# A two-layer megakernel on eight cores: score products over 64 rows, the second layernorm moved behind the down projection, eight residual buffers

**Profiler page.** How to read it: one execution, slowest core, us unless ns; L and a number is a source line. 1 busy time by engine, 2 the same in 40 slices (tenths; PEclk the granted TensorE clock), 3 DMA queues, 4 the chain that set the end, 5 groups by cost and what they waited for, 6 DMA issues and landing times.

```text
span 4159.1 us, 53724 instructions; the slowest of 8 cores (4116.3 to 4159.1 us)
## 1 busy us (share of the span) xinstructions
PE 3448.1 (83%) x17784; PEld 1453.0 (35%) x17784; DVE 2149.5 (52%) x3027; ACT 1727.9 (42%) x2620; POOL 347.7 (8%) x226
## 2 busy tenths in 40 slices
PE   1887989889997788789483798889996889879998
PEld 1421222212223333444231345434442345434444
DVE  6677676765664588831442667712121566722132
ACT  4655666767661333310430656341110655441010
POOL 2001111111120122200000000000000000000000
PEclk9955675856558899999695957789998976889999
DMA  3232333434324410022426100033245000034162
GB/s 94 55 97 86 108 107 115 132 108 116 119 78 147 127 31 21 31 82 97 127 55 173 31 1 1 11 51 61 36 66 96 1 1 1 22 50 71 26 132 76
DMA packets 143457, 295.46 MB, mean 71 GB/s; under 512 B 13784, under 2 KB 79576, under 8 KB 138840
## 3 DMA queue, kind: packets, MB, share of 16 engines
q1 hardware_dynamic: 111704, 217.56, 16.3%
q0 software_dynamic: 31488, 74.46, 10.8%
HBM read 292.10 MB, written 68.94 MB: 87 GB/s over the span
## 4 chain that ended last, share of the span: by engine, by line
PE 62%; DVE 11%; ACT 8%; issue 7%; DVEq 4%; DMA 4%; ACTq 2%; POOLq 1%; SPq 1%; POOL 0%
PE psA L1719 14%; PE psB L1744 7%; PE psB L742 6%; PE psA L721 6%; PE psB L745 4%; PE psA L1078 4%; PE psB L1607 3%; DMA x_s<-ARENA 2%; PE psA L1573 2%; DVEq L1181 2%; PE psA L725 2%; PE psB L1592 2%; PE psA L1686 1%; ACTq L1505 1%; DVE ARENA L1184 1%
## 5 line engine op out<-in xcount | busy, mean ns | idle before, releaser
L831 ACT ACTIVATE ARENA<-psA 128x1024 bf16<-128x1024 f32 (+3 forms) x640 | 557.7, 894 | 328.8 <-PE psA L721 173.0
L1719 PE MATMUL psA<-QBUF,ARENA 128*128 128x512 bf16 x2816 | 615.2, 381 | 20.0 <-DVE ARENA L1860 20.0
L1719 PEld LDWEIGHTS psA<-QBUF,ARENA 128*128 128x128 bf16 x2816 | 276.4, 98 | 355.3 <-issue 29.0
L1051 PE MATMUL psA<-ARENA 128*128 128x512 bf16 (+1 forms) x1536 | 328.4, 368 | 85.9 <-DVE QBUF L1151 79.3
L1812 ACT ACTIVATE ARENA<-psA,B1GC 128x512 bf16<-128x512 f32 x176 | 120.7, 687 | 638.0 <-PE psA L1719 638.0
L1860 DVE SCALAR_TENSOR_TENSOR ARENA<-psA,B1AC,ARENA 128x512 bf16<-128x512 f32 x176 | 131.9, 750 | 489.5 <-ACT ARENA L1812 489.5
L721 PE MATMUL psA<-ARENA 33*128 33x512 bf16 (+3 forms) x1280 | 313.1, 484 | 43.5 <-ACT ARENA L831 34.6
L742 PE MATMUL psB<-ARENA 128*64 128x512 bf16 (+3 forms) x1280 | 331.8, 515 | 11.9 <-DVE ARENA L884 11.9
L745 PE MATMUL psB<-ARENA,ONESL 128*64 128x512 bf16 (+3 forms) x1280 | 326.5, 507 | 0.0
L1744 PE MATMUL psB<-ARENA 128*128 128x512 bf16 x1408 | 305.0, 379 | 0.0
L1633 ACT ACTIVATE ARENA<-psA,stats 128x640 bf16<-128x640 f32 (+4 forms) x256 | 186.0, 727 | 204.8 <-DVE stats L1659 198.5
(11 more groups left out here) (303 smaller groups left out, 5156.0 us busy)
## 6 DMA issues: line engine op xcount, KB each, us to landing
ARENA<-w POOLq DMA_DIRECT2D x88, 512.0 KB, 5.2
QBUF<-wfp SPq DMA_DIRECT2D x34, 1024.0 KB, 8.9
ARENA<-x_s SPq DMA_DIRECT2D x48, 512.0 KB, 5.4
ARENA<-qr_s SPq DMA_DIRECT2D x136, 128.0 KB, 2.7
wq_s<-ARENA SPq DMA_DIRECT2D x34, 512.0 KB, 2.7
ARENA<-x_in SPq DMA_DIRECT2D x32, 512.0 KB, 5.2
x_s<-ARENA SPq DMA_DIRECT2D x32, 512.0 KB, 5.2
ARENA<-w POOLq DMA_DIRECT2D x2, 5632.0 KB, 36.6
```

The costliest lines, as they stand in the source:

```text
L831: e.activation(k.U0[:, i % 4, :, off:512], k.psA[:, b:b + 2, off:512], AF.Exp).then_inc(s.ex, 1)
L1051: mm = t.matmul(k.psA[:, 2 * (n % 2) + kind, 0:w], k.XQF[:, ic, 128 * j:128 * j + 128], k.WF[:, g % 2, kind, ic, 0:w], start=(ic == 0), st ...
L1719: mm = t.matmul(k.psA[:, 2 * (st % 2) + ag, :], k.W1S[:, n % 4, ag, ic, :], k.XH[:, ic, c:c + 512], start=(ic == 0), stop=(ic == 7))
```

**Old kernel.**

| what | before |
|---|---|
| median of 3 runs | 4160.48 us |
| profiled execution, its span | 4160.64 us, 4159.1 us |
| PE, PEld busy | 3448.1 us (83%), 1453.0 us (35%) |
| DVE, ACT, POOL busy | 2149.5, 1727.9, 347.7 us |
| granted TensorE clock, eight cores | 0.815 to 0.832 |
| score matmuls L721 | 1280 records, 313.1 us, mean 484 ns |
| value products L742, row sums L745 | 331.8 and 326.5 us, means 515 and 507 ns |
| exponentials L831 (ACT) | 640, 557.7 us, mean 894 ns |

**Task.**

```python
x = L0_attn_x                                 # (8, 2048, 1024) f32; one sequence per core
xn = layernorm(x)
x = x + diff_attention(xn) + fp4_mlp(xn)      # layer 0; the mlp is 2816 wide, 4-bit quantized
xn = layernorm(x)
x = x + linear_attention(xn) + local_blocks(xn)   # layer 1; two blocks of window attention and mlp
# diff_attention, 16 heads, 4 shared k and v, head dim 64
s1 = einsum(q1, k1) * 32**-0.5                # q1, q2: the two halves of 32 dims, after rope
s2 = einsum(q2, k2) * 32**-0.5
y = (softmax(causal(s1)) - sigmoid(lam) * softmax(causal(s2))) @ v
out = (y / rms(y) * rms_weight) @ Wout.T
# linear_attention
out = (theta @ phi.T / 32) @ g                # theta, phi: 256 wide, g: 1024 wide
```

**Modification.** The query and key tiles of the first attention get zeros in rows 33 to 63 and 97 to 127 (written by GpSimd), and the score matmuls contract over 64 rows instead of 33. The layernorm of layer 1 is computed tile by tile from the sums that the down projection leaves on chip, in two buffers, and its transposes are put into TensorE's order two tiles behind; the stage of its own goes. The residual tiles of the linear attention have eight buffers, and eight loads are issued ahead. The first input load is issued before the first barrier. The barriers are renumbered.

```diff
     g.drain().then_inc(s.iota, 1)
-    g.memset(k.KP[32:33, :, :], -1.0)
-    g.memset(k.KP[96:97, :, :], -1.0)
+    for r in (32, 96):
+        g.memset(k.KP[r:r + 32, :, :], 0.0)
+    g.drain()
+    for r in (32, 96):
+        g.memset(k.KP[r:r + 1, :, :], -1.0)
...
+    for n in range(3):
+        pool_proj_tile(k, s, n)
+    k.meet(g, 2)
+    g.iota(k.TG, pattern=[[1, T]], base=0, channel_multiplier=0,
+           allow_small_or_imprecise_dtypes=True).then_inc(s.grid, 1)
+    pool_zero0(k, s, 0)
+    for n in range(3, 10):
+        g.wait_ge(s.pj, 4 * (n - 2))
+        pool_proj_tile(k, s, n)
+        if n < 6:
+            pool_zero0(k, s, n - 2)
+
+def pool_zero0(k, s, g):
+    k.ge.drain()
+    for r in (32, 96):
+        zero = k.ge.memset(k.QP[r:r + 32, 4 * g:4 * g + 4, :], 0.0)
+    zero.then_inc(s.zq, 1)
+
+def pool_proj_tile(k, s, n):
+    k.ge.dma_start(out=k.WA[:, n % 3, :, :], in_=k.h["wqk"][n]).then_inc(s.wa[n % 3], 16)
...
         sy.wait_ge(s.rp, 4 * n + 4)
         if n >= 2:
             sy.wait_ge(s.bt, 4 * n - 4)
+        if n >= 2:
+            sy.wait_ge(s.zq, (n - 2) // 2 + 1)
...
     for j in range(2):
-        mm = t.matmul(k.psA[:, 2 * (i % 2) + j, off:512], k.KP[64 * j:64 * j + 33, h // 4, 128 * kt:128 * kt + 128],
-                      k.QP[64 * j:64 * j + 33, h, cols], start=True, stop=not diag, tile_position=(64 * j, 0))
+        mm = t.matmul(k.psA[:, 2 * (i % 2) + j, off:512], k.KP[64 * j:64 * j + 64, h // 4, 128 * kt:128 * kt + 128],
+                      k.QP[64 * j:64 * j + 64, h, cols], start=True, stop=not diag, tile_position=(64 * j, 0))
...
     if j >= 2:
         k.sy.wait_ge(k.so[j % 2], 16 * (8 + j // 2))
+        k.sy.wait_ge(k.s_ln.xn, 15 + j)
     k.sy.dma_start(out=k.X1T[:, j % 2, :], in_=k.x1r[:, j, :]).then_inc(k.ld[j % 2], 16)
...
     for j in range(1, NT):
         pe_ffn_dn(k, s, j)
+        if j >= 2:
+            pe_ln1(k, s, k.s_ln, j - 2)
+    pe_ln1(k, s, k.s_ln, NT - 2)
+    pe_ln1(k, s, k.s_ln, NT - 1)
+
+def pe_ln1(k, s, n, j):
+    t = k.te
+    if j < 2:
+        t.wait_ge(s.hc, 96)
+    else:
+        t.wait_ge(n.cp, NT + j - 1)
+    t.wait_ge(n.xn, NT + j + 1)
+    for i in range(8):
+        mm = t.transpose(k.psB[:, j % 2, :].bitcast(BF16)[:, 128 * i:128 * i + 128],
+                         k.XNT1[:, j % 2, 128 * i:128 * i + 128], k.idb[:])
+    mm.then_inc(n.tp, 1)
+
+def act_ln1_sq(k, s, n, j):
+    k.se.wait_ge(s.dn, j + 1)
+    if j >= 2:
+        k.se.wait_ge(n.sq, NT + j - 1)
+    k.se.activation(k.XSQ[:, j % 2, :], k.X1T[:, j % 2, :], AF.Square, accum_out=k.ssq[:, j:j + 1]).then_inc(n.sq, 1)
+
+def act_ln1_inv(k, n, j):
+    e = k.se
+    e.wait_ge(n.var, 5 + j)
+    e.activation(k.inv[:, j:j + 1], k.inv[:, j:j + 1], AF.Ln, bias=k.EPSC)
+    e.drain()
+    e.activation(k.inv[:, j:j + 1], k.inv[:, j:j + 1], AF.Exp, scale=-0.5).then_inc(n.inv, 1)
+
+def act_ln1_out(k, n, j):
+    k.se.wait_ge(n.tp, NT + j + 1)
+    k.se.activation(k.X[:, :, 2 + 128 * j:130 + 128 * j],
+                    k.psB[:, j % 2, :].bitcast(BF16).rearrange("p (a b) -> p a b", a=8),
+                    AF.Copy, bias=0.0).then_inc(n.cp, 1)
+
+def act_ln1(k, s, n):
+    for j in range(NT + 2):
+        if 1 <= j < NT + 1:
+            act_ln1_inv(k, n, j - 1)
+        if j < NT:
+            act_ln1_sq(k, s, n, j)
+        if j >= 2:
+            act_ln1_out(k, n, j - 2)
+
+def dve_ln1_norm(k, s, n, j):
+    v = k.ve
+    v.wait_ge(n.inv, 5 + j)
+    if j == 0:
+        v.wait_ge(s.ht, 96)
+    if j >= 2:
+        v.wait_ge(n.tp, NT + j - 1)
+    v.tensor_scalar(k.XNT1[:, j % 2, :], k.X1T[:, j % 2, :], k.ssum[:, j:j + 1], k.inv[:, j:j + 1],
+                    op0=ALU.subtract, op1=ALU.mult).then_inc(n.xn, 1)
+
+def dve_ln1_stat(k, n, j):
+    v = k.ve
+    mean, sq, iv = k.ssum[:, j:j + 1], k.ssq[:, j:j + 1], k.inv[:, j:j + 1]
+    v.drain()
+    v.tensor_scalar(mean, mean, 1.0 / D, None, op0=ALU.mult)
+    v.drain()
+    v.tensor_tensor(iv, mean, mean, op=ALU.mult)
+    v.wait_ge(n.sq, NT + j + 1)
+    v.drain()
+    v.scalar_tensor_tensor(iv, sq, 1.0 / D, iv, op0=ALU.mult, op1=ALU.subtract).then_inc(n.var, 1)
...
     act_ffn_hc(k, s, 95)
+    act_ln1(k, s, k.s_ln)
...
         add.then_inc(s.dn, 1)
+        v.drain()
+        v.tensor_reduce(k.ssum[:, j:j + 1], k.X1T[:, j % 2, :], axis=AX.X, op=ALU.add)
+        if j:
+            dve_ln1_norm(k, s, k.s_ln, j - 1)
+        dve_ln1_stat(k, k.s_ln, j)
+    dve_ln1_norm(k, s, k.s_ln, NT - 1)
...
     for j in range(NT):
         v.wait_ge(s.out, j + 1)
-        v.wait_ge(k.ld[j % 2], 16 * (8 * 2 + j // 2 + 1))
+        v.wait_ge(*lin_loaded(k, j))
         for oc in range(2):
-            add = v.tensor_tensor(k.XTb[:, j % 2, 512 * oc:512 * oc + 512],
-                                  k.XTb[:, j % 2, 512 * oc:512 * oc + 512],
-                                  k.psB[:, 2 * (j % 2) + oc, :], op=ALU.add)
+            x = k.XTb[:, j % 8, 512 * oc:512 * oc + 512]
+            add = v.tensor_tensor(x, x, k.psB[:, 2 * (j % 2) + oc, :], op=ALU.add)
         add.then_inc(s.add, 1)
 
+def lin_loaded(k, j):
+    b = j % 8
+    n = 16 * (j // 8 + 1)
+    if b < 4:
+        return k.tl[b], 64 + n
+    return k.s_q.ld[b - 4], (176 if b < 6 else 160) + n
+
+def sp_lin_load(k, s, j):
+    if j >= 8:
+        k.sy.wait_ge(k.s_ln.x[j % 4], 96)
+    k.sy.dma_start(out=k.XTb[:, j % 8, :], in_=k.x1r[:, j, :]).then_inc(lin_loaded(k, j)[0], 16)
+
 def sp_lin(k, s):
-    sy = k.sy
+    for j in range(8):
+        sp_lin_load(k, s, j)
     for j in range(NT):
-        if j >= 2:
-            sy.wait_ge(k.so[j % 2], 16 * (8 * 2 + j // 2))
-        sy.dma_start(out=k.XTb[:, j % 2, :], in_=k.x1r[:, j, :]).then_inc(k.ld[j % 2], 16)
-        if j:
-            sp_lin_store(k, s, j - 1)
-    sp_lin_store(k, s, NT - 1)
-    sy.wait_ge(k.so[0], 16 * 24)
-    sy.wait_ge(k.so[1], 16 * 24)
-
-def sp_lin_store(k, s, j):
-    k.sy.wait_ge(s.add, j + 1)
-    k.sy.dma_start(out=k.x1r[:, j, :], in_=k.XTb[:, j % 2, :]).then_inc(k.so[j % 2], 16)
+        k.sy.wait_ge(s.add, j + 1)
+        k.sy.dma_start(out=k.x1r[:, j, :], in_=k.XTb[:, j % 8, :]).then_inc(k.s_ln.x[j % 4], 16)
+        if 4 <= j < 12:
+            sp_lin_load(k, s, j + 4)
+    for b in range(4):
+        k.sy.wait_ge(k.s_ln.x[b], 128)
...
     pe_ffn(k, k.s_ffn)
     k.meet(t, 5)
-    pe_ln(k, k.s_ln, 1)
+    pe_lin(k, k.s_lin)
     k.meet(t, 6)
-    pe_lin(k, k.s_lin)
-    k.meet(t, 7)
...
     sp_consts(k)
+    sp_ln(k, k.s_ln, k.xr, 0)
     k.meet(sy, 1)
-    sp_ln(k, k.s_ln, k.xr, 0)
     k.meet(sy, 2)
     sp_proj(k, k.s_prj)
```

More of the change, by code:

```diff
@@ L1913, in dve_fin @@
 def dve_fin(k, s, j):
-    k.ve.wait_ge(s.ld[j % 4], 16 * (j // 4 + 5))
+    k.ve.wait_ge(s.ld[j % 4], 16 * (j // 4 + 7))
     k.ve.wait_ge(s.tp, j + 1)
@@ L1931, in pe_program @@
     k.meet(t, 5)
-    pe_ln(k, k.s_ln, 1)
+    pe_lin(k, k.s_lin)
     k.meet(t, 6)
-    pe_lin(k, k.s_lin)
-    k.meet(t, 7)
     for l in range(2):
         pe_qkv1(k, k.s_qkv1, k.s_wt, l)
+        k.meet(t, 7 + 3 * l)
+        pe_loc(k, k.s_loc, l)
         k.meet(t, 8 + 3 * l)
-        pe_loc(k, k.s_loc, l)
-        k.meet(t, 9 + 3 * l)
         pe_mlp(k, k.s_mlp, k.s_wt, l)
         if l == 0:
-            k.meet(t, 10)
+            k.meet(t, 9)
     for j in range(12, NT):
@@ L1959, in act_program @@
     k.meet(e, 5)
-    act_ln(k, k.s_ln, 1, k.X[:, :, 2:2050])
+    act_lin(k, k.s_lin, k.s_con1)
     k.meet(e, 6)
-    act_lin(k, k.s_lin, k.s_con1)
-    k.meet(e, 7)
     for l in range(2):
         act_qkv1(k, k.s_qkv1, l)
+        k.meet(e, 7 + 3 * l)
+        act_loc(k, k.s_loc, l)
         k.meet(e, 8 + 3 * l)
-        act_loc(k, k.s_loc, l)
-        k.meet(e, 9 + 3 * l)
         act_mlp(k, k.s_mlp, l)
         if l == 0:
-            k.meet(e, 10)
+            k.meet(e, 9)
 def dve_program(k):
@@ L1985, in dve_program @@
     k.meet(v, 5)
-    dve_ln(k, k.s_ln, 1)
-    k.meet(v, 6)
     dve_con1(k, k.s_con1)
     dve_lin(k, k.s_lin)
-    k.meet(v, 7)
+    k.meet(v, 6)
     for l in range(2):
         dve_qkv1(k, k.s_qkv1, l)
+        k.meet(v, 7 + 3 * l)
+        dve_loc(k, k.s_loc, l)
         k.meet(v, 8 + 3 * l)
-        dve_loc(k, k.s_loc, l)
-        k.meet(v, 9 + 3 * l)
         dve_mlp(k, k.s_mlp, l)
         if l == 0:
-            k.meet(v, 10)
+            k.meet(v, 9)
     for j in range(11, NT):
@@ L2006, in pool_program @@
     k.meet(g, 1)
-    k.meet(g, 2)
     pool_proj(k, k.s_prj)
@@ L2013, in pool_program @@
     k.meet(g, 5)
-    k.meet(g, 6)
     pool_lin(k, k.s_lin)
     pool_con1(k, k.s_con1)
-    k.meet(g, 7)
+    k.meet(g, 6)
     pool_weights(k, k.s_wt, 0)
@@ L2020, in pool_program @@
     for l in range(2):
+        k.meet(g, 7 + 3 * l)
         k.meet(g, 8 + 3 * l)
-        k.meet(g, 9 + 3 * l)
         pool_mlp(k, k.s_wt, k.s_mlp, l)
         if l == 0:
-            k.meet(g, 10)
+            k.meet(g, 9)
 def sp_program(k):
@@ L2040, in sp_program @@
     k.meet(sy, 5)
-    sp_ln(k, k.s_ln, k.x1r, 1)
+    sp_lin(k, k.s_lin)
```

(13 more changed lines are left out.)

**Predicted.** TensorE at the lower clock was taken to pace the attention, with exponentials the limit once the clock rises. 4160 - 120 (attention) - 30 (layernorm) - 47 (residual buffers) = about 3963 us; predicted 3960 us, 3860 to 4075.

**Outcome.** The kernel now needs 4.3% less time.

The changed kernel takes 3982.68 us (median of 3 runs, 3982.17 to 3988.7) against 4160.48 us: the ratio is 0.9571, 95% interval [0.9512, 0.963], 178 us less.

The account below looks back on a forecast made before the run.

Parts of the forecast that it names:

- The score rows lift the clock: Attention score matmuls: using 64 instead of 33 of each 64 rows fills the array, so TensorE's clock is expected to rise.
- The exponentials become the limit: Attention at the higher clock: ScalarE's exponentials set the pace at share 0.885, saving 203 us at most.
- the factor of 0.6: Attention: 0.6 of the 203 us counted, 120 us, because TensorE then idles more and the clock had fallen when less busy.
- The layernorm behind the down projection, 30 us: Second layernorm, a 56 us stretch: only transposes (13.65 us) and a tail of about 12 us remain, 30 us saved.
- The fear that the residual load, now also behind the normalization: Down projection: each of 16 steps waits 6 us, 96 us lost; with the clock staying and 77 saved, 4180 us.
- Eight residual buffers, 47 us: Linear attention's last stretch, 87 us, paced by loads and stores in two buffers: 40 us with eight, 47 saved.
- The start: Kernel start: the earlier input load and the zeroing on GpSimd, between weight loads, about cancel.

**Why the prediction was right.**

The forecast was 3960 us (3860 to 4075); measured are 3982.68 us. The main cause of the gain is TensorE's clock in the attention: with the score products alone put back to 33 rows the kernel took 4119.62 us, 137 us more. The terms, with what they came to; "median core" means the median over the eight cores of one execution:

**The score rows lift the clock: right, and the main cause.** The forecast said that score products over 64 of each 64 rows, 31 of them zeros, would raise TensorE's clock, since in the kernel before it was busy all of 8 us at a granted 0.50 (1.2 GHz), while full-array matmuls ran ahead of the slice with 1.00 (2.4 GHz). With the rows back at 33 and all else kept, the granted clock in the attention's last quarter was 0.57 instead of 0.88, and quarters 2 to 4 of its queries took 883.9 us by the median core, what they took before the change, against 776.1 us. That is 108 us of attention; of the whole it is 137 us by the medians of the runs and 114 us by the median core. The zeros change no result and add no record. It is the clock and not the score products alone: these took a mean of 394 instead of 533 ns in the last quarter, and the value products, whose instructions are the same, 419 instead of 564 ns, and 556 ns with the score rows back at 33.

The forecast's own evidence was thinner than the outcome. A pair of the same full-array matmuls had also run 5.6 us before the one ahead of the rise, at 998.42 us, without the clock rising, and with 33 rows the clock was at 1.00 in other slices (732 to 740 us, TensorE busy 5.92 of 8 us). What the rows changed is how long it stays down: with 33 rows eleven slices of 8 us in a row were at 0.50, before the change (860 to 948 us) and again with the rows put back (874 to 962 us); with 64 rows only two of 98 were, each alone. Why it does is open.

The Trainium skill, "TensorE: Matmul & The Clock Gate", Part 1, says that the clock is gated to 1.2 GHz by default, that activity releases it to 2.4 GHz, and that the gate looks at how busy the engine has recently been. The two levels agree with the trace, which has slices at 0.50 and at 1.00. Busy time alone does not explain it: a TensorE busy 8.00 of 8 us stayed at 0.50 with 33 rows, and one busy 5.41 of 8 us held 1.00 with 64.

**The exponentials become the limit: wrong.** The forecast priced the attention at the higher clock by ScalarE's share of one slice (0.885), at most 203 us, and took 0.6 of that because TensorE would idle more and the clock fall with it. The limit was another: ScalarE was busy 268.74 of 347 us in the last quarter, and with 73.5 us of its work left out the time of quarters 2 to 4 stayed (773.8 against 776.1 us). In its place stood the quantization of the fp4 weights, which runs beside the attention: its scales go to memory and come back spread, the small store queues behind a 1 MB load (7.7 us to land), VectorE waits (91.0 us in quarters 2 to 4, 23.3 us before the change), and with it what stands behind in its order. Leaving out most spreads gave 34 us; issuing the small store ahead of the load gave 25 us. The reason for the factor holds in part: the clock was at 0.88 to 0.91 and not at 1.00, and it did fall in places, to 0.64 in a slice with TensorE busy 5.19 of 8 us, though another slice as busy held 1.00. No run shows what these falls cost. That the forecast of 120 us came close to the 119 us of the slowest cores (108 us by the median core) is luck, since the factor of 0.6 was worked out from no row and left the quantization out. What holds the remaining 742 us, when the spreads are gone, is open: ScalarE is then busy 599.99 of 741 us, VectorE 584.94.

**The layernorm behind the down projection, 30 us: right in direction, but 43 us came.** The gap from the down projection to the linear attention fell from 65.7 to 28.5 us and the down projection grew from 167.2 to 173.3 us by the transposes within it: 31 us net, which looks like the forecast. But 11.6 us of the 28.5 are the price of the other term, the eight early residual loads: with these held back the gap was 16.9 us, and the net gain 43 us. The forecast had counted the transposes at what they took in the stage of their own, 13.65 us for 16 tiles; they added 6.1 us. The fear that the residual load, now also behind the normalization, makes each down-projection step wait 6 us did not come true: a tile takes 10.8 us, its matmuls' 10.36 us and the 0.45 us of transposes.

**Eight residual buffers, 47 us: about 30 us came.** The last stretch of the linear attention fell from 91.7 to 50.0 us, 42 us less, and moves 239 instead of 175 GB/s. What the forecast left out is that the eight early loads run beside the weight loads at the start of that stage. The first weight, for which the stage's first matmul waits, landed 21.1 us after its issue, and 6.0 us with the residual loads held back; the stage then began 11.6 us earlier. GpSimd's drain, which lasts until the last of these weights is in, took 33.50 and 20.56 us. The total of that run (3979.64 to 3988.3 us) did not show the 11.6 us.

**The start: wrong by 15 us.** The forecast let the earlier first input load and GpSimd's zeroing of the query rows cancel. Quarter 1 ended at 363.2 instead of 347.9 us; and with the score rows back at 33 it ended at 372.0 us, so the start cost 24 us, of which the higher clock gave 9 back. The earlier load shows no gain: GpSimd passed the barrier ahead of the projection at 84.2 to 84.3 us, before the change at 82.6 to 83.9 us. GpSimd's memsets of 14.86 us ran beside two VectorE operations, which took 7.96 and 7.87 us; with the memsets later they took 1.35 and 1.29 us. But other memsets still stood between the weight loads that GpSimd issues, 13.87 us for each pair, and only 4.7 us came back.

The Trainium skill, "SBUF — State Buffer", "SBUF: two separate sides", says that a GpSimd operation and a VectorE operation in a two-port mode take turns on one shared pair of ports, and that whichever starts first holds it for its whole instruction. The two VectorE times, each about half of the two memsets' 14.86 us, agree with that; no run shows the mode.

Together the forecast counted -197 us; by the median core it was -159 us, by the medians of the runs -178 us. By the median core the missing 38 us are the start (15 us), the attention (12 us), the layernorm and the residual buffers together (4 us: 73 instead of 77) and the stages that the forecast did not name (6 us).

**What to carry to other kernels.**

Read the granted clock of a stretch before its busy share: here a TensorE that was busy nearly all the time at a granted 0.55 ran at 0.88 once its pairs of score products used 64 rows each instead of 33, zeros included. Elsewhere that is worth a trial, which one run with the rows alone changed decides. When an engine gets faster, look at what was hidden under its old time: here a chain of small transfers behind large ones, on the same queue, set part of the pace. Work moved to an idle engine is not free if it slows a busy one beside it (1.35 to 7.96 us here) or stands in front of the loads which that engine issues. And where two changes meet in one stretch, a total that agrees can hide two errors: 43 and 30 us here, for 30 and 47 forecast.

**What was not expected of the hardware.**

- Rows that hold only zeros lifted the clock: with the 31 zero rows of 64 the granted clock in the attention's last quarter was 0.88, without them 0.57.
- TensorE's busy share of a slice did not tell the clock: in the changed kernel two slices with TensorE busy 5.19 of 8 us were at 1.00 and at 0.64, and one busy all 8.00 us at 0.66.
- GpSimd's drain lasted until the loads that it had issued were in: 33.50 us with a last landing of 32.5 us after issue, before the change 20.32 us with 19.3 us, and 20.56 us with 19.5 us when the residual loads were held back.
- A GpSimd memset on 32 partitions slowed a VectorE operation on 128 partitions from 1.35 to 7.96 us.
